# Unused bf16 products at the phase borders, memory scores over 128 rows, and expert up products ahead of the gates

## The diff under test

`warm` issues bf16 products of the identity matrix into a PSUM bank that nothing reads at that time; such calls are put in front of and behind the work of every phase. The memory scores contract over 128 rows instead of 65, and the added rows hold zeros. In the expert phase the up products of eight pairs, with their Silu results kept in eight buffers, are placed ahead of the down products, and the gate transposes stand between them; up products, gate transposes and first transposes share a ring of four banks that ScalarE empties in order. Expert weights are all loaded at the start of the phase, in pieces of four pairs; loads of gates are still three pairs deep, and released by the gate products (hw). hw has three buffers in place of two.

```diff
+        def warm(pe, to, n):
+
+            for _ in range(n):
+                pe.matmul(to, identb[:, :], over(identb[:, :], 4), start=True, stop=True, skip_group_check=True)
+
...
                     for g in range(NG + 1):
                         if g < NG:
                             transposes(g)
+                        else:
+                            warm(pe, bank(0, 1), 6)
                         if g:
                             numerators(g - 1)
+                        if g == NG:
+                            warm(pe, bank(0, 1), 8)
                         if g < NG:
                             projections(g)
                         if g:
                             transposed_result(g - 1)
                         if g < NG:
                             key_values(g)
+                        else:
+                            warm(pe, bank(0, 1), 4)
                         if g:
                             output(g - 1)
+                    warm(pe, bank(0, 1), 6)
...
                         pe.wait_ge(sem("w3_loaded"), 16)
+                    warm(pe, bank(1, OUT), 16)
                     transposes(0)
...
                     down(NG - 1)
+                    warm(pe, bank(0, 0), 6)
...
                     pe.wait_ge(sem(f"w{1 if L == 0 else 4}_loaded"), 16)
+                    warm(pe, bank(1, 0), 14)
...
                     if not causal:
+                        warm(pe, bank(0, 0), 16)
                         pe.wait_ge(n_("decay_rows"), 16)
...
+                    warm(pe, PS[:, 0, :], 4)
                     tail1(B - 1)
+                    warm(pe, PS[:, 0, :], 6)
                     tail2(B - 1)
+                    warm(pe, PS[:, 0, :], 3)
                     tail3(B - 1)
+                    warm(pe, PS[:, 0, :], 4)
...
-                    pool.memset(rk[0:MASK + 1], 0.0).then_inc(n_("cleared"), 1)
-                    pool.memset(rq[0:MASK + 1], 0.0).then_inc(n_("cleared"), 1)
+                    pool.memset(rk, 0.0).then_inc(n_("cleared"), 1)
+                    pool.memset(rq, 0.0).then_inc(n_("cleared"), 1)
...
+                    warm(pe, front(1, 2), 6)
                     transposes(0)
+                    warm(pe, front(1, 2), 3)
                     transposes(1)
                     pe.wait_ge(n_("front_w"), 1)
                     for g in range(NG):
+                        if g < 2:
+                            warm(pe, front(1, 2), 3)
+                        else:
+                            pe.wait_ge(n_("rk"), 1)
+                            warm(pe, PS[:, 7, :], 3)
                         pe.wait_ge(n_("hT"), g + 1)
...
-                        pe.matmul(score(k), rq[0:MASK + 1, k * P:(k + 1) * P], rk[0:MASK + 1],
+                        pe.matmul(score(k), rq[:, k * P:(k + 1) * P], rk,
                                   start=True, stop=True).then_inc(n_("scores"), 1)
...
+                    warm(pe, PS[:, 7, :], 4)
                     pe.wait_ge(n_("lrn"), NG)
...
+                    warm(pe, PS[:, 0, :], 3)
                     read_memory(NT - 1)
+                    warm(pe, PS[:, 0, :], 6)
...
+                    warm(pe, PS[:, 7, :], 18)
                     transposes(0)
...
+                        if k >= NT - 2:
+                            warm(pe, PS[:, 0, :], 3)
                         projection(k)
+                        if k == NT - 2:
+                            warm(pe, PS[:, 0, :], 5)
                         if k + 1 < NT:
                             transposed_result(k + 1)
+                    warm(pe, PS[:, 0, :], 4)
 
 
         def experts(cx, stats):
+            AHEAD = 8
             cut, at = arena(cx, SCRATCH)
+            HELD = [VA[:, n * T:(n + 1) * T] for n in range(4)] + [W[:, n * T:(n + 1) * T] for n in range(2)] + [cut(T), X[:, :]]
             HT = cut(T)
...
+            ITEMS = [("hT", g) for g in range(NG)]
+            for k in range(AHEAD):
+                ITEMS += [("up", k, c) for c in range(NG)]
+                if k == 1:
+                    ITEMS += [("shared", c) for c in range(NG)]
+                if 1 <= k <= NG:
+                    ITEMS += [("gates", k - 1)]
+            for k in range(AHEAD, EP):
+                ITEMS += [("up", k, c) for c in range(NG)]
+            PLACE = {item: i for i, item in enumerate(ITEMS)}
...
+                    for k in range(0, EP, WL):
+                        s = slice(k * P, (k + WL) * P)
+                        sp.dma_start(WU[:, s], wup[:, s]).then_inc(m_(f"wu{k // WL}"), 16)
+                    for k in range(0, EP, WL):
+                        s = slice(k * P, (k + WL) * P)
+                        sp.dma_start(WD[:, s], wdown[:, s]).then_inc(m_(f"wd{k // WL}"), 16)
+                    for g in range(NG):
+                        sp.wait_ge(n_("evicted"), PLACE["gates", g] + 1)
                         sp.dma_start(cwd[:, g * G:(g + 1) * G], chunk(CWT, g)[0:E]).then_inc(m_("cw_stored"), 16)
                     sp.wait_ge(m_("cw_stored"), 16 * NG)
                     for k in range(3):
                         spread(k, k)
                     for k in range(3, EP):
-                        sp.wait_ge(m_("down"), count(k - 3, 3))
-                        weights(k, k % 3)
+                        sp.wait_ge(m_("hw"), NG * (k - 2))
                         spread(k, k % 3)
...
+                            n = NG * k + c
+                            dve.wait_ge(n_("evicted"), PLACE["up", k, c] + 1)
+                            if n >= 3:
+                                dve.wait_ge(m_("down"), NG + n - 2)
+                            dve.tensor_tensor(hw[n % 3], chunk(CB[k % 3], c), held(k, c), ALU.mult)\
                                 .then_inc(m_("hw"), 1)
...
+                    def evict(item):
+                        i = PLACE[item]
+                        act.wait_ge(n_("ring"), i + 1)
+                        if item[0] == "hT":
+                            done = act.activation(chunk(HT, item[1]), ring(i), ACT.Copy)
+                        elif item[0] == "shared":
+                            done = act.activation(hs[item[1]][0:F], ring(i)[0:F], ACT.Silu)
+                        elif item[0] == "gates":
+                            done = act.activation(chunk(CWT, item[1])[0:E], ring(i)[0:E], ACT.Copy)
+                        else:
+                            k, c = item[1:]
+                            if k >= AHEAD:
+                                act.wait_ge(m_("hw"), NG * (k - AHEAD) + c + 1)
+                            done = act.activation(held(k, c), ring(i), ACT.Silu)
+                        done.then_inc(n_("evicted"), 1)
+
+                    for item in ITEMS[:NG]:
+                        evict(item)
                     for g in range(NG):
                         act.wait_ge(n_("affp"), g + 1)
                         act.activation(sg[g], affp(g), ACT.Sigmoid).then_inc(n_("sg"), 1)
+                    for item in ITEMS[NG:]:
+                        evict(item)
...
+                    def enter(item):
+                        i = PLACE[item]
+                        if i >= 4:
+                            pe.wait_ge(n_("evicted"), i - 3)
+                        return ring(i)
...
+                    def up(k, c):
+                        to = enter(("up", k, c))
+                        if c == 0 and k % WL == 0:
+                            pe.wait_ge(m_(f"wu{k // WL}"), 16)
+                        pe.matmul(to, WU[:, k * P:(k + 1) * P], chunk(HT, c), start=True, stop=True)\
+                            .then_inc(n_("ring"), 1)
...
+                    def gates(g):
+                        to = enter(("gates", g))
                         pe.wait_ge(n_("cw"), g + 1)
                         for t in range(GT):
-                            last = pe.transpose(spread_rows(g)[:, t * P:(t + 1) * P], cw[g][:, t * E:(t + 1) * E],
-                                                ident[:, :])
...
+                    def down(k, c):
+                        n = NG * k + c
+                        if c == 0 and k % WL == 0:
+                            pe.wait_ge(m_(f"wd{k // WL}"), 16)
+                        pe.wait_ge(m_("hw"), n + 1)
+                        pe.matmul(acc(c), WD[:, k * P:(k + 1) * P], hw[n % 3], start=False, stop=True,
+                                  skip_group_check=True).then_inc(m_("down"), 1)
...
+                    warm(pe, PS[:, 7, :], 14)
+                    for g in range(NG):
+                        turned(g)
+                    for g in range(NG):
+                        affinities(g)
+                    for k in range(AHEAD):
+                        for c in range(NG):
+                            up(k, c)
+                        if k == 1:
+                            for c in range(NG):
+                                residual(c)
+                                shared(c)
+                        if k == 2:
+                            for c in range(NG):
```

(111 more changed lines are left out.)

## The program it belongs to

```python
x += linear_attention_block(layernorm(x))       # elu features; MLP of 512, gelu
x += causal_cross_attention(ctx, layernorm(x))  # 16 heads of 8
x += memory(layernorm(x))   # scores = rq @ rk.T / sqrt(48) + mask over 512 slots; top 8; softmax; values; gate
x += performer_block(layernorm(x))              # causal prefix sums; MLP of 512, gelu
x += cross_attention_with_decay(layernorm(x), ctx, ctx)
x += experts(layernorm(x))

def experts(xf):                                # 64 experts of width 64, all computed for all tokens
    aff = xf @ centroids.T
    idx = top_k(aff + expert_biases, 8)
    w = sigmoid(aff[idx]);  w = w / (sum(w) + 1e-8);  cw = scatter(w, idx)   # T x 64 gates
    h = silu(einsum('td,edf->etf', xf, W_up))
    y = einsum('etf,efd->etd', h, W_down)
    return silu(xf @ Ws_up) @ Ws_down + einsum('etd,te->td', y, cw)
```

## Where the time went without the edit

| what | value |
|---|---|
| time, median of 3 | 1017.37 us (1015.04 to 1018.21) |
| profiled execution, its own time | 1015.1 us |
| its span | 1013.4 us |
| TensorE products busy | 890.4 us (88%) |
| VectorE / ScalarE / GpSimd busy | 532.5 / 406.3 / 126.1 us |
| mean granted TensorE clock | 0.943 |
| chain that ended last, main lines | PE L1796 12%, PE L1839 11% |

### Profiler output for the unedited kernel

The page is one execution under the profiler, slowest core; times in us unless marked ns, Lnnn a source line. Parts: engine busy times, 40 slices in busy tenths (PEclk is TensorE's granted clock), DMA queues, the critical chain, the costliest instruction groups (busy, mean ns, idle before and its releaser), DMA issues. The chain is left out here.

```text
span 1013.4 us, 19242 instructions
## 1 busy us (share of the span) xinstructions
PE 890.4 (88%) x7596; PEld 509.5 (50%) x7596; DVE 532.5 (53%) x1419; ACT 406.3 (40%) x735; POOL 126.1 (12%) x298
## 2 busy tenths in 40 slices
PE   3768889999997996996976999999965999999998
PEld 2536655555553564553654555555542434333433
DVE  4553645455434496798266566656244343434343
ACT  2443523444444663222534055555542233333333
POOL 4314110000001212461210200100000000000000
PEclk9969899999997697997988999999978999999999
DMA  5000100000000000000010000000003777776773
GB/s 185 1 1 3 40 1 2 2 2 2 2 2 1 1 1 1 0 1 1 1 41 1 1 3 4 3 3 4 2 17 83 176 168 175 162 177 163 167 180 93
DMA packets 19593, 47.33 MB, mean 47 GB/s; under 512 B 2608, under 2 KB 12848, under 8 KB 15408
## 3 DMA queue, kind: packets, MB, share of 16 engines
q1 hardware_dynamic: 19504, 46.10, 18.4%
HBM read 44.52 MB, written 1.57 MB: 45 GB/s over the span
## 5 line engine op out<-in xcount | busy, mean ns | idle before, releaser
L1088 DVE TENSOR_REDUCE AR<-PS 128x3 f32<-128x384 f32 (+1 forms) x256 | 159.9, 625 | 135.7 <-PE PS L958 73.1
L1175 ACT ACTIVATE AR<-PS 128x384 f32<-128x384 f32 (+1 forms) x256 | 139.1, 544 | 146.9 <-PE PS L958 79.9
L1759 DVE TENSOR_TENSOR AR<-AR 128x512 f32<-128x512 f32 x128 | 88.5, 692 | 148.8 <-ACT AR L1782 135.9
L1796 PE MATMUL PS<-AR 128*128 128x512 f32 x256 | 135.5, 611 | 10.4 <-DVE AR L1759 10.4
L1782 ACT ACTIVATE AR<-PS 128x512 f32<-128x512 f32 x128 | 76.4, 597 | 157.3 <-PE PS L1839 157.1
L1839 PE MATMUL PS<-AR 128*128 128x512 f32 x256 | 131.5, 596 | 0.0
L942 PE MATMUL PS<-KS,QS 32*128 32x256 f32 (+1 forms) x512 | 126.4, 326 | 0.0
L922 PE MATMUL PS<-QS,KS 32*128 32x256 f32 (+1 forms) x512 | 119.9, 313 | 4.6 <-ACT AR L1175 3.1
L933 PE MATMUL PS<-MT,SEL 32*128 32x256 f32 (+1 forms) x512 | 120.0, 313 | 0.0
L922 PEld LDWEIGHTS PS<-QS,KS 32*128 32x128 f32 x512 | 74.9, 183 | 69.1 <-issue 38.0
L1796 PEld LDWEIGHTS PS<-AR 128*128 128x128 f32 x256 | 40.4, 190 | 85.0 <-DVE AR L1759 83.6
(11 more groups left out here) (277 smaller groups left out, 1424.6 us busy)
## 6 DMA issues: line engine op xcount, KB each, us to landing
AR<-gates SPq DMA_DIRECT2D x64, 512.0 KB, 6.3
AR<-in_ctxT SPq DMA_DIRECT2D x8, 256.0 KB, 3.0
AR<-in_wup SPq DMA_DIRECT2D x32, 64.0 KB, 1.8
AR<-in_wdown SPq DMA_DIRECT2D x32, 64.0 KB, 1.9
W<-in_wts SPq DMA_DIRECT2D x2, 768.0 KB, 9.4
X<-in_x SPq DMA_DIRECT2D x4, 256.0 KB, 3.8
out_x<-AR SPq DMA_DIRECT2D x4, 256.0 KB, 2.3
RO<-in_rows SPq DMA_DIRECT2D x1, 738.0 KB, 6.8
```

What stands on the lines that cost most here:

```text
L1088: dve.tensor_reduce(M[b % 2][:, :, pos_], PS[:, a % 3, 0:NCOL].rearrange("p (x c) -> p x c", x=NBLK), AX_X, ALU.max).then_inc(n_("max"), 1)
L1175: act.activation(PT[:, h % 8, 0:NCOL], PS[:, 3 + slot(h) % 3, 0:NCOL], ACT.Exp)\
L1759: dve.tensor_tensor(hw[c % 2], chunk(CB[k % 3], c), si[c % 2], ALU.mult)\
L1796: pe.matmul(acc(c), lhs, hw[c % 2][0:rows_], start=False, stop=True, skip_group_check=True)\
```

## Forecast, written ahead of the run

TensorE was taken to bound the expert phase, layer norm and then half-clock TensorE the phase fronts. Memory 6, fronts 11, tails 1 and experts 10 summed to 28 us saved, so 990 us, range 975 to 1006.

## On the chip

The kernel now needs 1.5% less time.

The changed kernel took 1000.85 us (median of 4, 998.32 to 1002.69) against 1016.2 us before, a ratio of 0.9846 with a 95% interval of 0.9816 to 0.9877. The profiled execution took 998.32 us, its span is 996.5 us, and its mean granted clock rose from 0.943 to 0.991. So the direction was right, but of the 28 us forecast only 15 came.

The account below looks back on a forecast made before the run.

Parts of the forecast that it names:

- Experts: Expert phase: up products of eight pairs fill the 9.77 us wait for the gates; 15 us gained, some 5 lost, net 10.
- 15 us filled: Expert phase: the 9.77 us gate wait, the lost half of 4.19 us of transposes, and first products at 2.08 instead of 1.02.
- Fronts: Starts of six phases other than memory: warm products in idle time save about 1.8 us each, 11 us in all.
- the tails: Ends of phases: 1 us saved, net of warm products that delay real ones.
- Memory: Memory phase: warm products and 128 rows save 6 us, 3.6 from the scores, the rest from products around them.
- The strongest danger named: Borders and expert end: half-clock warm products cancel the fronts' gain, late gates cost over 9.77 us; then about 1022 us.

## Review

### Why the prediction was right on the direction and wrong on where the time comes from

**Main cause, shown.** The kernel became faster because eight pairs of up products now run while the gates are chosen, stored and spread; before, TensorE stood empty for 9.77 us there and then worked some 4 us at half clock. With the new expert phase alone the kernel took 1004.73 us against 1016.51, which is 11.8 of the 15.4 us measured for the whole change. With five pairs ahead instead of eight the wait came back at 9.89 us and the expert phase grew from 253.18 to 259.76 us. It stayed 5.6 us below the 265.35 us before, so not all of the gain hangs on that wait.

**Experts, forecast 10 us net, measured 12.2 in the profiles: the mechanism right, the size near with some luck in its parts.** It was forecast as 15 us filled and 5 lost again at the end, where each pair has 3.4 us of down products against two loads of 512 KB. The loss is real: four waits of 5.1 us in all, with the DMA engines full at 215 GB/s, and they vanish when the last pairs load half of their gates (expert phase 247.04 us). The 15 us filled do not come out of their own terms: the wait of 9.77, half of the 4.19 us of half-clock transposes and 1.06 us of the first products add up to 12.9. Nor did the transposes give their half: with the experts alone changed they still took 4.20 us, and the phase was as short (253.29 us). In their place came what the forecast did not have: two waits of 0.68 us that are gone, and faster rounds. One up and one down product took 1.746 us together before, when each down product's weight load waited for VectorE's gate product, and 1.717 us after, which is some 2.7 us over the 94 rounds left (an estimate from these two numbers). Whether the up products ahead or the third buffer brought that was not separated.

**Fronts, forecast 11 us and 1 at the tails, measured 3.6 in the profiles: the failed step.** It was taken that each of six fronts would give back about 1.8 us once the clock stays up. Three did nearly that: the two MLPs 1.2 and 1.4 us, the first cross attention 1.6. Linear attention, whose warm products stand only at its end, gave 0.2. Performer attention gave 0.5, although its front gave the 1.8 us forecast (its loop starts 18.37 us into the phase instead of 20.15): at its end five warm products stand between two products that followed each other after 0.56 us before and after 2.13 now. In the five other profiles with these warm products that phase lasted 83.71 to 85.24 us, longer than the 83.53 before; no run took its last warm products out alone. The second cross attention lost 1.2: its front had gained, but 16 warm products were put before a wait that had already ended, in line with ready transposes, and cost 3.46 us. Without them that phase fell from 236.23 to 233.02 us. So the term that failed is the 1 us for the tails and for warm products that delay real ones: in two phases such products cost as much as the front gave or more, and in both places the row behind them shows no wait.

**Memory, forecast 6 us, measured 1.0 in the changed kernel's profile and 1.0 to 2.7 in the five others with this phase: the failed step.** The forecast read a TensorE that was busy for nearly 5 of 5 us at clock 0.50 as the bound, and took the half clock to last some 5 us after an idle border; in this phase it was granted 0.50 from 320 to 330 us and again from 340 to 350 us, then with TensorE busy for 9.88 of 10 us. The scores did become faster (7.17 to 4.25 us for the first eight instructions), yet in the changed kernel's profile the first search for the top 8 started 24.19 us into the phase instead of 23.72: the clock had fallen all the same, and four warm products at half clock (1.87 us) stood ahead of the scores. Where the clock was up it started at 22.59 to 23.06 us, and even there only 2.1 to 2.7 us were gained. Up to the scores ScalarE's chain, which waits for GpSimd's clearing until 7.77 us into the phase in both kernels, probably has its part in the pace; no run tested that. From there VectorE's search sets a tile at 2.5 us in both kernels, with VectorE busy for 15.79 of 16 us (from 358 us before, from 354 us after): the transposes of consecutive tiles start at 358.48, 360.99 and 363.49 us before, at 354.06, 356.57 and 359.07 after. So from there on a faster TensorE gives nothing. Which part of the gain came from 128 rows and which from warm products was not separated.

**What the prediction did not have: the time spreads.** With everything changed but the experts, the median of ten executions was only 2.6 us below before, and the interval of the ratio, 0.9963 to 1.0007, includes no change; the best of them, the profiled one, is some 4 us below that median. Times follow the mean granted clock, 1009.56 us at 0.983 and 1020.10 at 0.971. In two of the five profiles with warm products but none inside the attention loop's last steps, the clock fell to 0.50 in the last 20 us of the first cross attention and that phase lasted 225.00 and 226.48 us, against 218.2 to 218.3 in the other three. With the experts alone changed, and no warm products, four executions lay within 2.1 us. What in the warm products brings this on stays open: one more product in each of those last steps left a spread of 13.3 us.

The range of 975 to 1006 us held because it was wide and the experts gave what was forecast; of the 18 us forecast for memory, fronts and tails 4.6 came. The strongest danger named, gates so late that the loads at the end cost more than the wait filled, did not come: the first down product starts with no idle time before it.

### What to carry to other kernels

Fill a wait with work that must be done anyway before filling it with work that holds the clock up: the former gave 11.8 us here, the latter a change that the interval cannot tell from none. Before taking the half clock as a loss, look at what the next engine does: a product that ends earlier counts only if someone waits for it. An unused product costs nearly its full time where the product behind it was ready (3.46 us for sixteen here), so look first for a wait in that row. Moving products ahead makes the end leaner, so look at what then sets its pace, here the loads of the gates at 3.4 us of products a pair.

### What the runs showed of the hardware that was not expected

TensorE lost its full clock at a wait of 0.51 us, and only in some executions. With the warm products ahead of the decay table taken out it was busy for 9.49 of 10 us from 290 to 300 us, in the 32-row steps of the attention; the clock fell there to 0.50, the lower of its two levels, and stayed at 0.50 from 300 to 310 us with TensorE busy for 10.00 of 10 us. With half of the last gates left out it fell just behind the same wait (0.99 from 290 to 300 us, 0.50 from 300 to 310). Three other executions of the same instructions have that wait too and were granted 1.00 behind it. The Trainium skill, in "TensorE: Matmul & The Clock Gate", section "HAM oscillation — how this bites in real kernels", puts the return to the lower clock down to idle gaps of the engine. The traces agree at the phase borders (0.50 at the performer front, behind 7.11 us of idle time, in the kernel before), but the same short gap goes with both clocks here, so it does not settle the case alone; the measurement decides, and the cause stays open.

The kernels with warm products and the old expert phase were also less steady than the kernel before beside them: ten executions spread over 10.5 us where fifteen of the kernel before spread over 3.6, and twelve, with twenty more warm products, over 13.3 us where seventeen of the kernel before spread over 7.2.
